# The last layer norm of a decoder layer: the inverse roots of its last two token groups on other engines, and the last scatters' waits

## The diff under test

Three things change. GpSimd's inverse root is kept for groups 0 to 2; for groups 3 and 4 together (five tiles) ScalarE takes one root, placed ahead of its work on group 2, and VectorE inverts it and makes one Newton step. VectorE then applies group 4 itself, while ScalarE applies groups 2 and 3, and group 4 is stored ahead of group 3. In the slots that stand outside the loop (0 to 7 and 20 to 22) a scatter waits for its own tile only, not for both tiles of its slot.

```diff
@@ -196,6 +196,8 @@
         ve3 = sb("ve3", [P, TILES])
         rstd3 = sb("rstd3", [P, TILES])
         nmr3 = sb("nmr3", [P, TILES])
+        eps_sb = sb("eps_sb", [P, 1])
+        std3, inv3, sq3, cor3 = (sb(n, [P, TILES]) for n in ("std3", "inv3", "sq3", "cor3"))
         o_sb = itn_row[:, :].rearrange("p (t d) -> p t d", d=P)
 
 
@@ -260,12 +262,14 @@
         returned = [sem(f"returned{r}") for r in range(RING)]
         GROUPS = [(0, 3), (3, 7), (7, 11), (11, 14), (14, TILES)]
         ld_y = [sem(f"ld_y{q}") for q in range(len(GROUPS))]
+        JOINT = 3
+        std_ok, root_in, root_ok, o2_ok = sem("std_ok"), sem("root_in"), sem("root_ok"), sem("o2_ok")
         z1_ok, z_ok, z_ps = sem("z1_ok"), sem("z_ok"), sem("z_ps")
         zsteps, mv3_ok, ve3_ok, rstd3_ok, nmr3_ok, o_ok, stored = (
             sem(n) for n in ("zsteps", "mv3_ok", "ve3_ok", "rstd3_ok", "nmr3_ok", "o_ok", "stored"))
 
         CONSTS = 18
-        VCONSTS = 5
+        VCONSTS = 6
         SPLIT_AT = {1: range(0, EXPERTS // 2), 2: range(EXPERTS // 2, EXPERTS)}
         W_LOADS, CTX_LOADS, BIG_LOADS = 4, 5, 3
         xT_dram = xT.rearrange("d (n c) -> d n c", c=2 * P)
@@ -431,8 +435,9 @@
             expert_tiles(sp, load_row)
 
             load_results(sp, 0)
-            for q, (t0, t1) in enumerate(GROUPS):
-                sp.wait_ge(o_ok, t1)
+            for q in (0, 1, 2, 4, 3):
+                t0, t1 = GROUPS[q]
+                sp.wait_ge(*((o2_ok, t1 - t0) if q == 4 else (o_ok, t1)))
                 sp.dma_start(out_dram[:, t0:t1, :], o_sb[:, t0:t1, :]).then_inc(stored, 16)
             sp.wait_ge(stored, 16 * len(GROUPS))
 
@@ -554,8 +559,11 @@
             scatter(L, 1, L // 2, 2)
 
             def give_back(j, i, r):
-                wait_apart(pool, (yw_ok, 2 * (j + 1)), (ridx_ok, j + 1))
-                for t in range(2):
+                known = isinstance(j, int)
+                wait_apart(pool, (ridx_ok, j + 1), *(() if known else ((yw_ok, 2 * (j + 1)),)))
+                for t in range(2):
+                    if known:
+                        pool.wait_ge(yw_ok, 2 * j + t + 1)
                     pool.indirect_dma_start(y_rows, bass.IndirectOffsetOnAxis(ap=ridx[r][:, t:t + 1], axis=0),
                                             y_sb[r][:, t, :], None).then_inc(returned[r], 16)
 
@@ -563,7 +571,7 @@
                 give_back(j, j // RING, j % RING)
             expert_tiles(pool, give_back)
 
-            for q, (t0, t1) in enumerate(GROUPS):
+            for q, (t0, t1) in enumerate(GROUPS[:JOINT]):
                 pool.wait_ge(mv3_ok, t1)
                 pool.tensor_scalar(ve3[:, t0:t1], mv3[:, t0:t1, 1], LN_EPS, None, ALU.add).then_inc(ve3_ok, 1)
                 pool.wait_ge(ve3_ok, q + 1)
@@ -1045,9 +1053,19 @@
             expert_tiles(act, expert_tile)
 
             load_results(act, 1)
-            for q, (t0, t1) in enumerate(GROUPS):
+            act.preload_act_table(ACT.Sqrt)
+            act.wait_ge(vconsts, VCONSTS)
+            for q, (t0, t1) in enumerate(GROUPS[:JOINT + 1]):
+                if q == JOINT - 1:
+                    j0 = GROUPS[JOINT][0]
+                    act.wait_ge(mv3_ok, TILES)
+                    act.activation(std3[:, j0:TILES], mv3[:, j0:TILES, 1], ACT.Sqrt, bias=eps_sb[:, 0:1],
+                                   scale=1.0).then_inc(std_ok, 1)
                 act.wait_ge(nmr3_ok, q + 1)
-                act.wait_ge(rstd3_ok, q + 1)
+                if q < JOINT:
+                    act.wait_ge(rstd3_ok, q + 1)
+                else:
+                    act.wait_ge(root_ok, 1)
                 for t in range(t0, t1):
                     act.activation(o_sb[:, t, :], z(q, t), ACT.Identity, bias=nmr3[:, t:t + 1],
                                    scale=rstd3[:, t:t + 1]).then_inc(o_ok, 1)
@@ -1060,6 +1078,7 @@
                 dve.wait_ge(s, count)
 
             dve.memset(ones16[:, :], 1.0).then_inc(vconsts, 1)
+            dve.memset(eps_sb[:, :], LN_EPS).then_inc(vconsts, 1)
             dve.sem_inc(pos_read, 1)
             dve.memset(macc[0][:, :], 0.0).then_inc(macc_ok, 1)
             dve.memset(share[:, :, :], 1.0).then_inc(share_ok, 1)
@@ -1499,12 +1518,30 @@
                     dve.wait_ge(z_ok, 1)
                 for t in range(t0, t1):
                     dve.bn_stats(st3[:, t, :], z(q, t)).then_inc(zsteps, 1)
-                if q:
+                if 0 < q < JOINT:
                     shift3(q - 1)
                 for t in range(t0, t1):
                     dve.wait_ge(zsteps, t + 1)
                     dve.bn_aggr(mv3[:, t, :], st3[:, t, :]).then_inc(mv3_ok, 1)
-            shift3(len(GROUPS) - 1)
+            shift3(JOINT - 1)
+
+            j = slice(GROUPS[JOINT][0], TILES)
+            dve.wait_ge(std_ok, 1)
+            link(root_in, 1, dve.reciprocal(inv3[:, j], std3[:, j]))
+            link(root_in, 2, dve.tensor_tensor(sq3[:, j], inv3[:, j], inv3[:, j], ALU.mult))
+            dve.wait_ge(mv3_ok, TILES)
+            link(root_in, 3, dve.scalar_tensor_tensor(out=cor3[:, j], in0=mv3[:, j, 1], scalar=LN_EPS, in1=sq3[:, j],
+                                                      op0=ALU.add, op1=ALU.mult))
+            link(root_in, 4, dve.scalar_tensor_tensor(out=sq3[:, j], in0=cor3[:, j], scalar=-3.0, in1=inv3[:, j],
+                                                      op0=ALU.add, op1=ALU.mult))
+            dve.tensor_scalar(rstd3[:, j], sq3[:, j], -0.5, None, ALU.mult).then_inc(root_ok, 1)
+            dve.scalar_tensor_tensor(out=nmr3[:, j], in0=mv3[:, j, 0], scalar=0.5, in1=sq3[:, j],
+                                     op0=ALU.mult, op1=ALU.mult).then_inc(nmr3_ok, 1)
+            dve.wait_ge(root_ok, 1)
+            dve.wait_ge(nmr3_ok, JOINT + 1)
+            for t in range(*GROUPS[JOINT + 1]):
+                dve.tensor_scalar(o_sb[:, t, :], z(JOINT + 1, t), rstd3[:, t:t + 1], nmr3[:, t:t + 1],
+                                  ALU.mult, ALU.add).then_inc(o2_ok, 1)
 
 
 # ---- launch: one core; x and the context also transposed, the projections as (input, output)
```

## The program it belongs to

```
y_sel = y[topk_idx.T, tok[None, :]]
out = jnp.einsum('kt,ktd->td', topk_scores.T, y_sel)
...
m = mean(x);  v = var(x)
return (x - m) / sqrt(v + 1e-5)        # x = x2 + out, last axis of 128
```

## Baseline

| what | value |
|---|---|
| time, median of 3 executions | 251.68 us (250.29 to 363.08) |
| the profiled execution: time, span | 248.95 us, 247.2 us |
| busy share: PE, DVE, ACT, POOL | 85%, 57%, 47%, 49% |
| TensorE's granted clock, mean | 0.989 |
| TensorE's 16 matmuls of the last sum (groups 1 to 4) | 230.57 to 236.95 us |
| ScalarE's last output tile ends | 241.44 us |
| a load of a table on ScalarE (two in the span) | 1283 ns each |

### Its profile

The page is one execution under the profiler, slowest core; times in us unless marked ns, Lnnn a source line. Parts: engine busy times, 40 slices in busy tenths (PEclk is TensorE's granted clock), DMA queues, the critical chain, the costliest instruction groups (busy, mean ns, idle before and its releaser), DMA issues.

```text
span 247.2 us, 5603 instructions
## 1 busy us (share of the span) xinstructions
PE 209.7 (85%) x1417; PEld 156.4 (63%) x1418; DVE 141.9 (57%) x561; ACT 115.9 (47%) x280; POOL 122.3 (49%) x153
## 2 busy tenths in 40 slices
PE   2799999696988979787898699699999999999930
PEld 1256855364544535455576579599999999978510
DVE  0348999878879787974666742424443334430540
ACT  2476458435355454524732455355556655500270
POOL 8005012415766584837764875445556555561360
PEclk9999999999999999999999999999999999999995
DMA  6999995060715344341014213212222212114941
GB/s 181 305 327 322 336 338 166 12 225 4 246 35 179 101 132 147 91 148 43 32 57 110 68 54 98 66 44 89 88 86 76 86 59 80 46 42 133 230 117 53
DMA packets 31541, 31.21 MB, mean 126 GB/s; under 512 B 3408, under 2 KB 27984, under 8 KB 31424
## 3 DMA queue, kind: packets, MB, share of 16 engines
q1 hardware_dynamic: 26224, 23.66, 32.2%
q0 software_dynamic: 2528, 5.22, 6.4%
q10 hardware_dynamic: 2768, 2.08, 3.2%
HBM read 13.13 MB, written 16.78 MB: 121 GB/s over the span
## 4 chain that ended last, share of the span: by engine, by line
PE 49%; POOL 9%; DVE 9%; issue 6%; ACT 5%; POOLq 1%; ACTq 0%; DVEq 0%
PE ps L824 17%; PE ps L808 5%; PE ps L809 4%; PE ps L810 4%; POOL x_rows L511 4%; PE ps L868 4%; POOL rstd L484 2%; PE ps L624 2%; PE ps L794 2%; ACT pay L941 2%; PE ps L632 2%; PE ps L641 2%; PE ps L873 2%; PE ps L609 2%; ACT x L919 1%
## 5 line engine op out<-in xcount | busy, mean ns | idle before, releaser
L559 POOL DMA_INDIRECT y_rows<-prod,ridx x46 | 44.0, 957 | 34.2 <-DVE ridx L1435 24.9
L1030 ACT ACTIVATE g_sb<-ps,b_sb 128x256 f32<-128x256 f32 x92 | 36.1, 474 | 29.5 <-PE ps L810 29.5
L824 PE MATMUL ps<-w_sb,g_sb 128*128 x368 | 45.2, 276 | 0.0
L824 PEld LDWEIGHTS ps<-w_sb,g_sb 128*128 128x128 f32 x368 | 42.9, 192 | 0.8 <-issue 0.4
L511 POOL DMA_INDIRECT x_rows<-pay,rowi x32 | 34.4, 1076 | 14.0 <-issue 7.3
L1445 DVE TENSOR_TENSOR ysum<-ps,b_sb 128x256 f32<-128x256 f32 x23 | 9.8, 425 | 45.2 <-PE ps L824 45.2
L624 PE MATMUL ps<-kv,upto 128*128 128x512 f32 x64 | 32.5, 613 | 0.9 <-DVE kv L1092 0.9
L808 PE MATMUL ps<-xeT,w_hi 128*128 128x256 f16 x92 | 25.1, 273 | 3.9 <-DVE xeT L1429 1.5
L809 PE MATMUL ps<-xeT,w_hi 128*128 128x256 f16 x92 | 25.1, 273 | 0.0
L810 PE MATMUL ps<-xeT,w_lo 128*128 128x256 f16 x92 | 25.1, 273 | 0.0
L1126 DVE TENSOR_TENSOR prod<-qn,ps 128x512 f32<-128x512 f32 x32 | 21.6, 683 | 1.6 <-DVE qn L1113 0.9
(11 more groups left out here) (164 smaller groups left out, 379.3 us busy)
## 6 DMA issues: line engine op xcount, KB each, us to landing
x_rows<-padding SPq DMA_DIRECT2D x9, 1040.0 KB, 7.8
kv<-x_rows SPq DMA_DIRECT2D x23, 130.0 KB, 2.1
w_raw<-w_dram SPq DMA_DIRECT2D x1, 2048.0 KB, 10.1
xT_sb<-xT_dram SPq DMA_DIRECT2D x8, 128.0 KB, 3.5
x_sb<-x_dram SPq DMA_DIRECT2D x8, 128.0 KB, 2.9
x_all<-pay SPq DMA_DIRECT2D x8, 128.0 KB, 2.2
x_rows<-padding SPq DMA_DIRECT2D x1, 910.0 KB, 6.2
ctx_sb<-ctxT_dram ACTq DMA_DIRECT2D x1, 768.0 KB, 6.5
```

What stands on the lines that cost most here:

```text
L559: pool.indirect_dma_start(y_rows, bass.IndirectOffsetOnAxis(ap=ridx[r][:, t:t + 1], axis=0), y_sb[r][:, t, :], None).then_inc(returned[r], 16)
L824: last = pe.matmul(y_bank(j, r)[:, t * P:(t + 1) * P], g, w2_sb[:, bass.ds(e * FF + f * P, P)], start=(f == 0), stop=(f == FC - 1))
L1030: act.activation(g_sb[r % 2][:, f * ET:(f + 1) * ET], h_bank(j, r)[f], ACT.Gelu, bias=b1_sb[:, bass.ds(e * FC + f, 1)], scale=1.0 / W1_SCA ...
```

## A guess before measuring

The prediction took a chain of small steps in the last 25 us, ending with ScalarE's tiles and the last store, to set the end. Scatters -0.26, norm -0.6, store +0.3 gave about -0.6 us: 250.7 us, range 249.0 to 252.4.

## On the chip

The edit saved 1.4% of the run time.

The changed kernel takes 247.24 us (median of 4 executions, 245.09 to 248.25), the kernel before 251.08 us (median of 4). The ratio is 0.986, 95% interval 0.982 to 0.990: faster by 1.4%, about 3.5 us (2.4 to 4.6). One execution of the kernel before, of 363.08 us, counts in its median and is left out of the ratio.

The account below looks back on a forecast made before the run.

Parts of the forecast that it names:

- ScalarE, with the root put ahead of group 2, takes over the end: Last norm: ScalarE's root, then its tiles of groups 2 and 3, end near 240.8 us instead of 241.44 us, gaining 0.6 us.
- the last store's length: End of the output: the last store, of three tiles instead of two, lands 0.3 us later after its issue.
- The scatters: Slot 21: waiting for the first tile alone starts its scatters, and the later groups' loads, about 0.26 us earlier.
- the 82 matmuls hold group 1: Loads of the last groups: group 1 gains nothing from earlier scatters, staying held by the 82 matmuls ahead of it.
- The output: Last output tiles: ScalarE ends near 240.8 us, VectorE near 240.0 us; ScalarE formerly ended at 241.44 us, a 0.6 us gain.
- The rival: ScalarE's root: table loads before and behind it, 1.28 us each, giving about 252.6 us; no chance of its own stated.

## Review

### Why the prediction was wrong

I forecast 250.7 us (249.0 to 252.4), a gain of about 0.6 us. The kernel gained about 3.5 us and took 247.24 us, below the range. The direction was right; the sum was made along the wrong path.

**The step that failed** was that "ScalarE, with the root put ahead of group 2, takes over the end": I let the last output tile and its store end the kernel, and put what GpSimd does at the end at nothing. GpSimd ends it. All engines meet at the end of the program, each behind a last DRAIN instruction, and GpSimd's drain is through only about 6.55 us behind its last operation; those of TensorE, VectorE and ScalarE are through within 0.06 us. Before, GpSimd's last power ended at 240.40 us, its drain at 246.9 us, the span at 247.2 us, while SyncE had been done with the last store since 243.5 us. The change takes two rounds of GpSimd away at the end; its last operation comes 3.40 us earlier, counted in both executions from the start of the last slot's second expert layer (the mark), and so does the end of the span.

The runs that show it: with the two rounds put back on GpSimd alone, results unread and output untouched, the end came 2.2 us later. With one memset of 0.10 us on GpSimd placed behind ScalarE's last tile, it came 2.94 us later, and the ratio to the kernel before was 0.998. With the output tiles 0.48 us later and GpSimd as changed, the end did not move. With the power left out and no round at all on GpSimd behind its last scatter, the end came 1.05 us sooner and followed the last store's landing.

**Where the 3.40 us come from.** Before, GpSimd's two last rounds ended 3.18 us behind the round of group 2. Of this GpSimd idled 0.95 us, as the brackets show, until VectorE's statistics came:

```profile
237.73 0.24 POOL L568 TENSOR_SCALAR ve<-mv 128x3 f32<-128x3 f32 x1 [0.51 <-DVE mv L1506]
...
239.37 0.23 POOL L568 TENSOR_SCALAR ve<-mv 128x2 f32<-128x2 f32 x1 [0.44 <-DVE mv L1506]
```

VectorE asked for GpSimd's factor of one group ahead of the aggregation of the next, so each had to wait for the other. With the two rounds put back into the changed kernel, where VectorE no longer asks so, they took 2.21 us. So 2.21 us are the rounds themselves and 0.97 us are these waits. The other 0.22 us are that group 2's round ends earlier; 0.16 us of it are the scatters, by the run that put their waits back, and 0.06 us stay open.

**The sign of it in the profile of before.** The chain of waits ended thus:

```profile
240.63 0.46 ACT itn_row L1052
241.09 0.35 ACTq L66
```

It stops at 241.44 us in a span of 247.2 us. Of the 5.8 us behind it the forecast changed nothing but the last store's length. The last store takes 1.8 us to land; of the rest, SyncE spent 3.7 us waiting for another engine's end, which stands in SyncE's waits and which the forecast left out. A chain that stops short of the span leaves a piece to explain, and here that piece was what the change moved.

**The scatters.** I forecast 0.26 us of earlier loads; they came 0.77 us earlier. The 0.26 us were nearly right for the tile itself: by the records the first tile is done 0.23 us ahead of where the second was. Besides, the first scatter of the last but one slot now starts 0.28 us behind its tile, where it started 0.82 us behind the second one. The wait for the weighted tile was formerly followed by another wait and an increment, and now stands last; that this makes the other 0.54 us is argued, not tried apart. The forecast let all of its 0.26 us reach the end; of the 0.77 us only 0.16 us did. That the 82 matmuls hold group 1 was right: they end 13.79 us behind the mark in every run.

**The output.** I put its end 0.6 us earlier at 240.8 us; in the two profiled executions it was 1.65 us earlier against the mark, and the stores had landed 1.08 us earlier. Two things were too small: the loads' earlier start, and TensorE's sums, which end 20.11 us behind the mark before and 19.38 us after, where I had left them at their place. The last store, now of three tiles, was put at 0.3 us more from issue to landing; it took 0.57 us more (2.39 against 1.82 us). But this is not the measured gain: had the stores set the end in both kernels, it would have been about 1.08 us.

**The rival** that I named, a load of a table on each side of the root, did not come: one load of 1.28 us stands at 228.44 us, in ScalarE's idle time, and the root at 238.42 us is followed by an output tile at 238.65 us. Its price was not that of the sum: two loads of 1.28 us on top of 250.7 us make 253.3 us, not 252.6 us. Nor does the forecast name its base: 250.7 us and the gain of 0.6 us make 251.3 us, which lies between two ordinary executions of the kernel before, 250.29 and 251.68 us.

### What to carry to other kernels

Look at what ends the span behind the last useful instruction: compare the last store's landing with each engine's final drain, and account for every microsecond between the end of the chain and the end of the span. In these runs GpSimd's drain set the end wherever its last operation ended less than about 6.5 us ahead of the last store's landing, and a memset of 0.10 us was enough for it; such an operation is worth moving to another engine or ahead. Here the stores take over once GpSimd ends 1.2 us earlier still (26.71 us of its drain against 25.55 us of the stores); beyond that nothing more is won.

### What the runs showed of the hardware

GpSimd's final drain ended 6.535 to 6.554 us behind its last operation in all seven profiled kernels, whether that was a power on 2 to 4 columns, a memset of one column or an indirect DMA, and whether or not other engines were still at work. The drains of TensorE, VectorE and ScalarE ended 34 to 53 ns behind their own last operation in the same kernels, and SyncE's took 13 ns. What GpSimd does in that time no trace shows.
